# Scores of two units issued back to back in every second step of the first attention

**Profile.** One profiled execution on the slowest core, in us unless ns is written; L12 is line 12 of the kernel. 1 busy time (PEld: TensorE's weight loads), 2 busy tenths in 40 slices (PEclk: granted clock), 3 DMA queues, 4 the chain that ended last, 5 costly groups with the idle time before them and its releaser, 6 DMA issues.

```text
span 2729.9 us, 33093 instructions; the slowest of 8 cores (2710.4 to 2729.9 us)
## 1 busy us (share of the span) xinstructions
PE 2158.0 (79%) x9790; PEld 848.9 (31%) x9984; DVE 1193.8 (44%) x2015; ACT 1131.2 (41%) x1376; POOL 776.8 (28%) x608
## 2 busy tenths in 40 slices
PE   3688788888878746656669999997757568999998
PEld 1222222222222212222234444443222223444443
DVE  2444544454555455656652222112665663222255
ACT  1167677777767303554542221122544543112100
POOL 2212323333342335542301000223634410100144
PEclk9899999998989878877889999998878779999999
DMA  6100002020011241112326320533021144522143
GB/s 173 39 8 9 1 8 39 9 47 9 16 39 39 85 140 47 43 51 78 93 93 111 60 39 16 130 118 118 16 93 43 36 132 99 101 39 39 55 165 129
DMA packets 51640, 177.65 MB, mean 65 GB/s; under 512 B 6672, under 2 KB 7056, under 8 KB 49040
## 3 DMA queue, kind: packets, MB, share of 16 engines
q1 hardware_dynamic: 36352, 124.15, 13.2%
q0 software_dynamic: 15120, 51.39, 11.2%
HBM read 184.95 MB, written 41.95 MB: 83 GB/s over the span
## 4 chain that ended last, share of the span: by engine, by line
PE 62%; DVE 13%; issue 9%; DMA 5%; ACT 5%; POOL 4%; SPq 1%; DVEq 0%; ACTq 0%; another core or an unknown queue 0%; POOLq 0%
PE PS L1061 21%; PE PS L1076 11%; PE PS L943 7%; PE PS L909 5%; PE PS L986 5%; PE PS L1025 3%; PE PS L978 3%; DMA spill_x<-ARENA 2%; PE PS L997 2%; POOL ARENA L869 2%; PE PS L955 1%; PE PS L1021 1%; DVE ARENA L1280 1%; DVE ARENA L1279 1%; PE PS L1035 1%
## 5 line engine op out<-in xcount | busy, mean ns | idle before, releaser
L1351 ACT ACTIVATE ARENA<-PS,gbias 128x1024 bf16<-128x1024 f32 x512 | 556.4, 1116 | 210.6 <-PE PS L910 207.3
L1061 PE MATMUL PS<-ARENA 128*128 128x512 bf16 x2758 | 611.4, 381 | 3.1
L1061 PEld LDWEIGHTS PS<-ARENA 128*128 128x128 bf16 x2816 | 276.6, 98 | 334.1 <-issue 6.7
L943 PE MATMUL PS<-ARENA 128*128 128x512 bf16 x997 | 322.5, 405 | 42.1 <-ACT ARENA L1351 22.3
L1147 DVE SCALAR_TENSOR_TENSOR ARENA<-PS,b_s,ARENA 128x512 bf16<-128x512 f32 x176 | 132.0, 751 | 470.5 <-ACT ARENA L1395 470.5
L1395 ACT ACTIVATE ARENA<-PS,b_s 128x512 f32<-128x512 f32 x176 | 121.0, 688 | 459.5 <-PE PS L1061 457.0
L1076 PE MATMUL PS<-ARENA 128*128 128x512 bf16 x1378 | 306.6, 380 | 5.8 <-DVE ARENA L1147 4.2
L1025 PE MATMUL PS<-ARENA 128*128 128x512 bf16 x496 | 150.1, 438 | 102.2 <-ACT ARENA L1425 88.8
L748 POOL TENSOR_TENSOR ARENA<-ARENA 128x512 bf16<-128x512 f32 x64 | 81.3, 1270 | 510.1 <-DVE ARENA L1282 510.1
L1358 ACT ACTIVATE ARENA<-PS,lbias 128x1024 bf16<-128x1024 f32 x144 | 155.8, 1088 | 157.1 <-PE PS L920 156.9
L909 PE MATMUL PS<-ARENA 64*128 64x512 bf16 x512 | 206.7, 404 | 15.0 <-ACT ARENA L1351 9.3
(11 more groups left out here) (120 smaller groups left out, 2700.4 us busy)
## 6 DMA issues: line engine op xcount, KB each, us to landing
ARENA<-spill_x SPq DMA_DIRECT2D x80, 512.0 KB, 4.1
spill_x<-ARENA SPq DMA_DIRECT2D x64, 512.0 KB, 3.8
ARENA<-l_w POOLq DMA_DIRECT2D x44, 512.0 KB, 5.2
ARENA<-x SPq DMA_DIRECT2D x32, 512.0 KB, 4.5
ARENA<-l_w POOLq DMA_DIRECT2D x44, 256.0 KB, 8.7
ARENA<-xpos SPq DMA_DIRECT2D x8, 1024.0 KB, 7.6
ARENA<-spill_x SPq DMA_DIRECT2D x32, 256.0 KB, 3.2
out<-ARENA SPq DMA_DIRECT2D x16, 512.0 KB, 2.7
```

The costliest lines, as they stand in the source:

```text
L943: k = e.matmul(bank(4 + h), m.V[a][i][:, 64 * h:64 * h + 128], P[:, h * 512:(h + 1) * 512], start=first, stop=final)
L1061: k = e.matmul(bank(2 * p + ag), m.W1[cc % 4][:, c * 256 + ag * 128:c * 256 + ag * 128 + 128], m.XW[b][:, c, :], start=c == 0, stop=c == 7)
L1351: e.activation(m.P[u % 3], bank(2 * (u % 2), 2), AF.Exp, bias=gbias[a % 2][:, b:b + 1], scale=GSCALE).then_inc(s.S_exp, 1)
```

**Starting point.**

| what | value |
|---|---|
| time, median of 3 runs | 2736.99 us (2732.34 to 2871.53) |
| the profiled execution | 2731.71 us, span 2729.9 us on the slowest core (cores from 2710.4) |
| busy share of the span: PE, ACT, DVE, POOL | 79%, 41%, 44%, 28% |
| the first and the last start of line 909 (first attention) | 147.0 us, 947.7 us |
| exponentials of the first attention | 512, 556.4 us busy, 1116 ns mean |
| two score starts in the last pair (five job matmuls and two value matmuls between them) | 903.27 us and 905.21 us |

**Task.**

```python
def attn(x, ...):                      # 16 heads of 64, rope on q and k
    q, k, v = heads(x@wq+bq), heads(x@wk+bk), heads(x@wv+bv)
    q, k = rope(q, k)
    logits = einsum('bhqd,bhkd->bhqk', q, k) * 64**-0.5
    return merge(softmax(logits) @ v) @ wo + bo
def layer(x, ...):                     # twice
    h = shift_token(x)
    ...                                # 8 heads, l2norm, xpos, window 512
    x = x + local_attention(q, k, v) @ wo
    h = layernorm(shift_token(x))
    a, g = split(h @ w1 + b1)
    return x + (a * gelu(g)) @ w2 + b2
x = layernorm(x + attn(x, ...))        # the first attention
x = layernorm(x + layer(layer(x)))
```

**Modification.** Only TensorE's program changes. In an even step of the first attention it issues the scores of unit u and of unit u+1 before the jobs and the values; in an odd step it issues none. The waits inside `tensor_scores` and the programs of the other engines, as well as the buffers, stay as they are. The windowed attentions (kind "l") are issued as before.

```diff
-                if st.qk is not None:
+                if st.qk is not None and CHUNKS[UNITS[st.qk][0]][0] == "l":
                     tensor_scores(e, st.qk)
+                elif st.qk is not None and st.qk % 2 == 0:
+
+                    tensor_scores(e, st.qk)
+                    tensor_scores(e, st.qk + 1)
                 for g, m0, m1 in st.segs:
                     tensor_job(e, g, m0, m1)
                 if st.av is not None:
                     tensor_values(e, st.av)
```

**Effect.** Slower: a run takes 1.2% more time than it did.

The changed kernel takes 2767.3 and 2767.7 us, where the kernel before takes about 2735: a ratio of 1.0119 with a 95% interval of 1.0101 to 1.0137, so 1.2% or some 32 us slower. That lies inside the predicted range.

What follows compares the result with a forecast made beforehand. TensorE and ScalarE were taken as nearly level in the first attention, with a new loop costing time: +85 us loop, -7 last pair, -10 half-clock steps, -25 absorbed waits, sum +43; forecast 2780 us, range 2735 to 2825.

Steps and rivals of the forecast that it cites:

- The loop: First attention: scores(u+1) need exp(u-1), exp(u+1) needs the buffer values(u-2) free; 2.75 us per pair of steps against 2.16 to 2.5.
- the hand-over from an exponential to TensorE: In the first attention's loop: 0.39 us pass from an exponential's end to TensorE's start.
- the scores and one job: In the loop on TensorE: the scores take 0.32 us and one job matmul 0.22.
- values until the exponential: In the loop: the values take 0.22 us plus 0.50 until ScalarE starts.
- the exponential itself: In the loop on ScalarE: the exponential takes 1.1 us.
- The loop's price over all steps: First attention: 0.25 to 0.19 us more per step with 1.3 to 1.9 jobs, over some 375 full-clock steps +85 us.
- The part given back: TensorE's idling inside each pair absorbs part of the waits for bank copies and evictions: about -25 us.
- The saved changes between 64-row and 128-row matmuls: First attention, TensorE: half the changes go; one back and forth costs some 0.21 us, so 0.1 saved per step.
- gained in the last pair: Last pair of heads, first attention: steps with five jobs gain 0.1 us each, -7 us in all.
- the steps where the granted clock was the lower of its two levels: Steps at the half clock, about a fifth of the time: some -10 us.

**Why the prediction was right, and which terms were off.**

The prediction said 2780 us (2735 to 2825), slower by about 43 us; measured were 32 us (ratio 1.0119, interval 1.0101 to 1.0137).

**The main cause.** A unit is one tile of 128 keys against a block of 512 queries: scores (two 64-row matmuls), one exponential, values (two 128-row matmuls). With the scores of units u and u+1 issued together in an even step, the exponential of unit u+1 needs values(u-2), which free its probability buffer and now stand behind both scores and the step's projection matmuls ("jobs"); and the second scores need the exponential of unit u-1. Exponential, second scores, jobs, values and the next exponential become one closed loop over the third probability buffer. The trace shows its turn at 2.56 us with one job matmul in the even step and 2.77 with two, against 2.16 for two steps before with one job each and 2.58 with two each (1.08 and 1.29 a step). Giving the changed kernel a fourth probability buffer took it from 2767 to 2721.2 us, while the same buffer in the kernel before changed nothing (2734.8 us). Moving the values ahead of the jobs, with three buffers, brought 2738.4 us.

**The loop, named ahead and right in kind, was sized too long.** The prediction put it at 2.75 us with one job matmul; it is 2.56. The term that was mis-sized is the hand-over from an exponential to TensorE, taken as 0.39 us. For the scores, which are what waits in the loop, the chain shows 0.14; in all eight cores of the changed kernel they start 0.14 to 0.15 us after the exponential that the profile names. The 0.39 was no such hand-over but was read at the first values of a block of queries, unit 320:
```profile
639.17 0.68 DVE L1107 COPY ARENA<-PS 128x512 f32<-128x512 f32 x1
...
640.32 0.59 PE L943 MATMUL PS<-ARENA 128*128 128x512 bf16 x2 [1.28 <-ACT ARENA L1351]
```
The exponential that had ended at 639.93 is that of unit 322, and these values don't need it. What the program has them wait for besides is VectorE's copy of a bank, which ended at 639.85, 0.47 us before them. On this core of the kernel before, 31 first values of a block waited: 23 started 0.25 to 0.29 us after the copy and 8 started 0.41 to 0.47 us after it (seven of these at the first block of a pair of heads, where the program has further waits ahead of them), while their distance from the last exponential is anything from 0.11 to 1.95. So when a matmul waits for several engines, the one named last need not be the one that held it. The other terms erred less: the scores and one job took 0.71 (predicted 0.54), values until the exponential 0.59 (predicted 0.72), the exponential itself 1.12 (1.1).

**The loop's price over all steps was put at +85 us, and that was too much.** With the measured turns it comes to some 52 us, an estimate. In the first three pairs of heads most pairs of steps hold four jobs, and there the loop's 2.77 us stand against 2.58 before, 0.095 us a step where the prediction had 0.19. In the next four they hold two or three, 2.56 or 2.77 against 2.16 or 2.37, 0.17 a step where it had 0.25. Over its 160 and 215 steps that makes 15 and 37 us. More jobs lengthen the loop, but they lengthen TensorE's own pace as well, by both steps' jobs where the loop has only the even step's. The attention grew in this order, by 6 us in the first three pairs (304.7 to 310.7), where the prediction's terms give 31 before anything is given back, and by 21 in the next four (373.1 to 394.2), where they give 54. TensorE's waits at the scores grew by 86 us, from 9.3 to 95.4, but that is idle time and no measure of this price: 86 more there and 31 less elsewhere would make 55, and from the first to the last exponential the two traces differ by 33 (799.1 and 832.0). TensorE was thus at work some 22 us less, for which the saved changes of matmul shape are the likeliest reason; that was not taken apart.

**The part given back was foreseen and a little too small.** The prediction took 25 us off for other waits that TensorE's idle time would absorb. Evictions and bank copies together fell from 126.6 (39.2 + 27.5 + 22.3 + 17.1 + 16.7 + 3.8) to 95.6 us (33.3 + 26.1 + 13.3 + 13.0 + 9.0 + 0.9), so 31 us.

**The saved changes between 64-row and 128-row matmuls gave less than their price.** The prediction took 0.21 us for a change there and back, 7 us gained in the last pair and 10 in the steps where the granted clock was the lower of its two levels (the latter was not measured by itself). The last pair grew from 121.3 to 123.3 us instead: in its first block of queries no jobs stand, ScalarE sets the pace and the loop costs 2.2 us (17.1 to 19.3 for 16 steps), and later the second scores wait with the five jobs shut in behind them, as in this stretch of the changed kernel's timeline:
```profile
906.22 0.39 PE L914 MATMUL PS<-ARENA 64*128 64x512 bf16 x1
908.20 0.37 PE L913 MATMUL PS<-ARENA 64*128 64x512 bf16 x1 [1.59 <-ACT ARENA L1355]
...
908.52 1.25 PE L1001 MATMUL PS<-ARENA 128*128 128x512 bf16 x5
```
The saving is real where nothing waits. In the changed kernel with four buffers these two steps show both cases:
```profile
643.48 0.39 PE L914 MATMUL PS<-ARENA 64*128 64x512 bf16 x1
...
643.70 0.38 PE L914 MATMUL PS<-ARENA 64*128 64x512 bf16 x1
...
648.17 0.39 PE L914 MATMUL PS<-ARENA 64*128 64x512 bf16 x1
...
648.58 0.37 PE L914 MATMUL PS<-ARENA 64*128 64x512 bf16 x1
```
At 643 the second scores follow after 0.22 us, the distance of two matmuls of one kind. At 648 they wait: their exponential ended at 648.44, they start 0.14 us after it and 0.41 after the first scores, and this wait uses up the 0.19 that the pairing saves. The two kernels with four buffers differ by 14 us, where 256 changes saved in full at 0.21 us would be 54. How much of the 14 us is the changes of shape and how much the order was not taken apart. The Trainium skill, TensorEngine Tiling (Array Packing), section Key Properties, says that changing the tiling mode drains TensorE; the trace before is in line with that, in that scores are followed by the next matmul after 0.32 us and not 0.22, but doesn't show what happens in between.

**Luck.** The mechanism was right, and the total came near because two errors offset each other: a loop put some 33 us too dear, and 17 us of saved changes of which the last pair shows none. With the terms as measured, 52 for the loop, 31 given back and 2 lost in the last pair, the sum is 23; for the remaining 9 of the 32 us, in which the steps at the lower clock stand, no run gives the cause.

The clock has no part in it: the mean granted clock was 0.904 on the slowest core before (span 2729.9) and 0.907 after (2765.8).

**What to carry to other kernels.**

Grouping two pieces of work on an engine that works in order brings the second one forward and moves what stands behind it back, here the values that free a buffer. Before grouping two issues, write down the loop through every ring of buffers (who frees it, what stands ahead of that in the same queue) and compare its turn with the pace of the busiest engine: here 2.56 against 2.16 us. If the group is to stay, add a buffer to the ring or put the freeing work first: +32 us became -14 us with one buffer more, and nothing that could be measured with the values moved ahead of the jobs.

Before taking a hand-over from a wait in a profile, check in the program that the waiting instruction needs what the profile names: here 0.39 us was read where it is 0.14.

**What was not expected of the hardware.**

Scores that waited for an exponential started 0.14 to 0.15 us after its end, on all eight cores of the changed kernel (1771 waits). Values that waited for VectorE's copy of a bank mostly started 0.25 us after its end, on all eight cores of the kernel before and after.

A saved change of matmul shape is worth nothing where the second of two grouped matmuls has to wait as long as the change took: 0.41 us between them where 0.22 is possible, with the exponential's end 0.14 us before the second.
